# One edge column of each of five chunks fetched row by row by SyncE instead of by GpSimd's indirect gather

### What is the reference?

```python
zs = ZU[:, src, :]
zd = ZU[:, dst, :]
logits = (zs * zd).sum(-1) / scale
exp_l = jnp.exp(logits - seg_max[:, dst])
alpha = exp_l / (seg_sum[:, dst] + 1e-16)
weighted = alpha[..., None] * zs
agg = segment_sum(weighted, dst)
```

### What was edited?

The last column of each of the chunks 0 to 4 is no longer gathered by GpSimd. SyncE copies the five index columns, which lie across partitions, into rows of a new tile `row_i`. For a column it then reads the 128 indices into registers, 16 at a time, and issues one DMA per edge, 128 per column, whose source row is taken from a register. The fetch of chunk 0 stands ahead of the bias copies, that of chunk 1 behind the first `zd` load, and those of chunks 2 to 4 behind the store of the chunk two before, whose landing is waited for. VectorE waits for both kinds of rows.

```diff
+ROW_COLS = (1, 1, 1, 1, 1, 0)
+ROW_AT = [sum(ROW_COLS[:c]) for c in range(C + 1)]
+LOADS = 16
...
+            sp.wait_ge(src_in, EDGE_INC)
+            for c in range(C):
+                for n in range(ROW_COLS[c]):
+                    u, col = ROW_AT[c] + n, AT[c + 1] - ROW_COLS[c] + n
+                    sp.dma_start(row_i[u:u + 1, :], src_i[:, col:col + 1], allow_slow_non_contiguous=True).then_inc(row_i_in, 16)
+            row_regs = [sp.alloc_register(f"sp_row{k}") for k in range(LOADS)]
+
+            def fetch_rows(c):
+
+                for n in range(ROW_COLS[c]):
+                    u, col = ROW_AT[c] + n, SIZES[c] - ROW_COLS[c] + n
+                    for p in range(0, Q, LOADS):
+                        sp.load(row_regs, row_i[u:u + 1, p:p + LOADS])
+                        for k in range(LOADS):
+                            r = sp.snap(row_regs[k], min_val=0, max_val=N - 1)
+                            sp.dma_start(slot[c % 2][p + k:p + k + 1, col, 0:KR], zu_dram[bass.ds(r, 1), :]).then_inc(row_in[c], 16)
+
+            sp.wait_ge(row_i_in, 16 * ROW_AT[C])
+            sp.wait_ge(zu_stored, PART_INC * G)
+            fetch_rows(0)
             sp.wait_ge(bias_split, 1)
             for n in range(3):
                 sp.dma_start(bias3[n:n + 1, :], bias_parts[:, n, :]).then_inc(bias_in, 16)
-            sp.wait_ge(zd_scattered, 16 * T)
...
+            sp.wait_ge(zd_scattered, 16 * T)
             for c in range(C):
                 if c:
                     sp.wait_ge(zd_free, c)
...
                 if c >= 1:
                     store_states(c - 1)
+                    if c + 1 < C and ROW_COLS[c + 1]:
+                        sp.wait_ge(state_stored[c - 1], 16)
+                        fetch_rows(c + 1)
+                else:
+                    sp.wait_ge(hot_used, HCH)
+                    fetch_rows(1)
...
-                gather(c, 0, SIZES[c])
+                gather(c, 0, SIZES[c] - ROW_COLS[c])
...
-                dve.wait_ge(zs_in[c], 16 * n)
+                dve.wait_ge(zs_in[c], 16 * (n - ROW_COLS[c]))
+                if ROW_COLS[c] > 0:
+                    dve.wait_ge(row_in[c], 16 * Q * ROW_COLS[c])
```

More of the change, by code:

```diff
@@ L291, in build @@
         dst_i = sb("dst_i", [Q, EP], I32)
+        row_i = sb("row_i", [ROW_AT[C], Q], I32)
         dst_f = sb("dst_f", [Q, EP])
@@ L357, in build @@
         zs_in = [sem(f"zs_in{c}") for c in range(C)]
+        row_in = [sem(f"row_in{c}") for c in range(C)]
+        row_i_in = sem("row_i_in")
         exp_in, exp_done = sem("exp_in"), sem("exp_done")
@@ L483, in store_states @@
                 if c == C - 2:
-                    sp.wait_ge(zs_in[C - 1], 16 * SIZES[C - 1])
+                    sp.wait_ge(zs_in[C - 1], 16 * (SIZES[C - 1] - ROW_COLS[C - 1]))
                 sp.dma_start(st_v[:, AT[c] * SW:AT[c + 1] * SW], edge_buf[0:Q, c % 2, 0:SIZES[c] * SW]).then_inc(state_stored[c], 16)
+            sp.wait_ge(zd_scattered, 16 * T)
             for c in range(C):
@@ L568, in _ @@
                     in_=zu_sb[:, t, :], in_offset=None, bounds_check=E - 1, oob_is_err=False).then_inc(zd_scattered, 16)
-            gather(0, SCATTER_COL, SIZES[0])
+            gather(0, SCATTER_COL, SIZES[0] - ROW_COLS[0])
             pool.wait_ge(hot_used, HCH)
-            gather(1, 0, SIZES[1])
+            gather(1, 0, SIZES[1] - ROW_COLS[1])
             for c in range(2, C):
                 pool.wait_ge(state_stored[c - 2], 16)
-                gather(c, 0, SIZES[c])
+                gather(c, 0, SIZES[c] - ROW_COLS[c])
             pool.wait_ge(flat_done, 1)
```

### What did one profiled run look like?

How to read it: one execution, slowest core, us unless ns; L and a number is a source line. 1 busy time by engine, 2 the same in 40 slices (tenths; PEclk the granted TensorE clock), 3 DMA queues, 4 the chain that set the end, 5 groups by cost and what they waited for, 6 DMA issues and landing times.

```text
span 898.9 us, 9179 instructions
## 1 busy us (share of the span) xinstructions
PE 522.5 (58%) x2493; PEld 362.8 (40%) x2494; DVE 609.5 (68%) x1602; ACT 234.1 (26%) x522; POOL 578.3 (64%) x608
## 2 busy tenths in 40 slices
PE   7476739536840585736620278703894288888840
PEld 7476724313410234323310145502574276666630
DVE  6999953899953894869910999894568923333317
ACT  2205002041103110231000300411397143333324
POOL 1277777777777777777777777723710667777740
PEclk9755557657665665557555566856785589999985
DMA  7597103232411414123411414121173023323248
GB/s 172 156 355 266 26 25 114 60 94 82 164 26 26 150 26 164 27 45 130 164 26 26 143 27 165 26 104 48 29 247 138 13 80 97 94 91 96 95 131 353
DMA packets 46013, 96.71 MB, mean 108 GB/s; under 512 B 16680, under 2 KB 30201, under 8 KB 44570
## 3 DMA queue, kind: packets, MB, share of 16 engines
q1 hardware_dynamic: 21846, 65.38, 19.9%
q0 software_dynamic: 20384, 29.24, 13.7%
q10 hardware_dynamic: 3748, 1.70, 0.7%
HBM read 52.71 MB, written 44.52 MB: 108 GB/s over the span
## 4 chain that ended last, share of the span: by engine, by line
POOL 51%; issue 21%; DVE 13%; PE 7%; DMA 5%; ACT 2%; POOLq 0%; SPq 0%; DVEq 0%
POOL edge_buf L551 41%; POOL expert_rows L616 5%; POOL zd_rows L566 3%; POOL xn_grad L604 2%; DMA xn_grad<-xn_table,in_row 2%; DVE edge_buf L1486 2%; PE bank L1069 1%; PE bank L1136 1%; DVE stats L1177 1%; PE bank L1146 1%; DVE acc L1741 1%; DVE acc L1744 1%; DVE xT L1667 1%; DVE xT L1671 1%; PE bank L1033 1%
## 5 line engine op out<-in xcount | busy, mean ns | idle before, releaser
L551 POOL DMA_INDIRECT edge_buf<-zu_table,src_i x416 | 394.1, 947 | 126.9 <-issue 126.9
L968 PE MATMUL bank<-wkv,xT 128*125 128x512 f32 x100 | 81.1, 956 | 85.9 <-DVE hbuf L1347 84.8
L1011 PE MATMUL bank<-w_sb,hbuf 128*125 128x256 f32 x100 | 44.3, 588 | 89.4 <-DVE acc L1364 89.4
L1456 DVE TENSOR_TENSOR zd_buf<-bank,edge_buf 128x512 f32<-128x512 f32 (+1 forms) x54 | 33.6, 666 | 82.7 <-DMA edge_buf<-zu_table,src_i 80.7
L1705 DVE TENSOR_TENSOR zd_buf<-bank,hbuf 128x256 f32<-128x256 f32 x56 | 23.8, 425 | 80.0 <-PE bank L1146 80.0
L1486 DVE TENSOR_TENSOR_SCAN edge_buf<-bank,s_last,edge_buf 128x84 f32<-128x84 f32 (+1 forms) x272 | 74.3, 354 | 0.0
L1415 DVE TENSOR_TENSOR_SCAN zd_buf<-bank,z_last,zd_buf 128x84 f32<-128x84 f32 (+1 forms) x256 | 73.3, 366 | 0.0
L616 POOL DMA_INDIRECT expert_rows<-zd_buf,out_row x56 | 57.2, 1021 | 24.6 <-issue 14.6
L968 PEld LDWEIGHTS bank<-wkv,xT 128*125 128x125 f32 x100 | 25.7, 285 | 111.1 <-DVE hbuf L1347 86.1
L604 POOL DMA_INDIRECT xn_grad<-xn_table,in_row x56 | 55.0, 983 | 21.3 <-issue 16.1
L706 ACT ACTIVATE bank<-zd_buf 128x512 f32<-128x512 f32 (+1 forms) x54 | 31.0, 584 | 135.3 <-DVE zd_buf L1456 91.2
(11 more groups left out here) (384 smaller groups left out, 1118.2 us busy)
## 6 DMA issues: line engine op xcount, KB each, us to landing
zd_rows<-hbuf SPq DMA_DIRECT2D x1, 13312.0 KB, 47.0
edge_states<-edge_buf SPq DMA_DIRECT2D x4, 3024.0 KB, 9.9
zd_buf<-zd_rows SPq DMA_DIRECT2D x4, 2688.0 KB, 9.3
edge_buf<-zu_table,src_i POOLq DMA_INDIRECT x416, 2.5
edge_buf<-expert_rows SPq DMA_DIRECT2D x4, 1280.0 KB, 9.8
acc<-in_x SPq DMA_DIRECT2D x5, 560.0 KB
xn_table<-edge_buf SPq DMA_DIRECT2D x5, 560.0 KB
out<-acc SPq DMA_DIRECT2D x5, 560.0 KB
```

Of the source, the lines that this page charges most:

```text
L551: gp.indirect_dma_start(out=slot[c % 2][:, j, 0:KR], out_offset=None, in_=zu_dram, in_offset=bass.IndirectOffsetOnAxis(ap=src_i[:, AT[c] + ...
L968: mm(bank[t % 2][0:P, :], xT[:, c, t * P:(t + 1) * P], wkv[:, c, :], start=c == 0, stop=False)
L1011: mm(y_psum, hT[:, g % 2, m, u * P:(u + 1) * P], w2_sb[:, m, :], start=m == 0, stop=False)
L1456: v.tensor_tensor(zd[:, o:o + w, :], zd_piece[u % 2][0:Q, 0:w * KR].rearrange("p (j f) -> p j f", f=KR), st[:, o - z0:o - z0 + w, 0:KR], A ...
```

### How fast was the old version?

| item | value |
|---|---|
| median of three runs | 899.22 us |
| profiled execution, its own time / its span | 900.74 us / 898.9 us |
| GpSimd busy | 578.3 us (64%) |
| VectorE busy | 609.5 us (68%) |
| share of the chain that ended last, GpSimd edge gathers (L551) | 41% |
| issue on that chain, all lines | 21% |
| zero fill of `zd_rows`, issue to landing | 47.0 us |
| load of one chunk of `zd_buf`, issue to landing | 9.3 us |
| store of one chunk of `edge_states`, issue to landing | 9.9 us |

### Did it help?

The kernel now needs 0.76% less time.

The changed kernel takes 891.89 us (median of 13 runs, 890.18 to 897.11) against 899.06 us for the kernel before in the same comparison (13 runs). The ratio is 0.9924, with a 95% interval from 0.991 to 0.9937; that is 7.2 us less, and between 5.7 and 8.1 us less by the interval. The profiled execution has a span of 889.5 us, 9.4 us less than the one of before; 6.8 of these lie ahead of chunk 4's product and 2.6 behind it, where nothing was changed and where the kept executions of all kernels here differ by up to 3.6 us (330.7 to 334.3), so the medians and not the two spans give the gain.

The account below looks back on a forecast made before the run. GpSimd's descriptor issue was taken as the bound: five columns of 1.25 us take 6.3 us off 899.2 us, giving 892.9 us, plus 0.6 us for small losses. Prediction 893.5 us, range 892 to 930.

Parts of the forecast that it names:

- The bound and the sum: GpSimd's gathers, chunks 0 to 4: 1.25 us a column; the wait ahead of chunk 4 survives, so five columns bring 6.3 us.
- small losses: On the whole time: 0.6 us added to the 892.9 us left after the gain, with no place named.
- The cost of a row: On SyncE's row fetches: with the register work 0.55 us a row, some 70 us a column.
- three small DMAs: On SyncE before the change: issued in a row they took 1.89 us, 0.63 each; one alone takes 0.32 us.
- The slack: VectorE's gather waits: 80.7 us in all, 2.70 ahead of chunk 4; the other three, 26 us each on average, absorb SyncE's delays.
- The other side: On SyncE: a row costs 0.7 us or more, delays reach chunk 4, about 930 us; slower by over 0.2% had chance 0.44.
- break-even of about 82 us a column: On SyncE's five fetches: a column may last about 82 us, 0.64 us a row, before the gain is gone.

### Why was the prediction right, and where its sizes were off?

**The bound and the sum: right.** The prediction said that GpSimd's issue of gathers bounds this part, that a column costs 1.25 us, and that the wait for the last column ahead of chunk 4 survives, so that five columns bring 6.3 us. GpSimd issued 411 gathers at 1.25 us each, VectorE's wait ahead of chunk 4 was 1.92 us and still ended on the gather, and the product of that chunk started 6.8 us earlier. The main cause of the 7.2 us (5.7 to 8.1 by the interval) is this relief of GpSimd. It was shown from both sides: with SyncE fetching the rows into an unread tile while GpSimd gathered all 416 columns the kernel took 899.4 us, 0.9998 of the kernel before; with the five columns off GpSimd and each filled by a single DMA of fixed rows it took 891.43 us, 0.9927. The two intervals leave room for a cost or a gain of the row fetches and the moved bias copies of about 1 us, and none was seen.

**Where the middle lay.** The forecast of 893.5 us put 0.6 us of small losses on top of the sum. The prediction gave no reason for these losses and no run shows them, and the measured 891.89 us lies 1.6 us under the forecast and just under the low end of 892 us. The range was wide upward, where nothing happened, and too tight downward, where the sum of 6.25 us had only the kernel's own spread of a microsecond or two around it. The interval of the measured gain holds 6.25 us, so no further source has to be found for the 0.9 us between them.

**The cost of a row: a size that was a little high.** The estimate was 0.55 us a row and 70 us a column, drawn from three small DMAs at 0.63 us each and a lone one at 0.32 us. Measured were 0.495 us and 63 us. With the source row fixed in the program a row took 0.298 us, so the DMA itself resembles the lone one, and the register adds 0.2 us: eight loads of 1.23 us (9.8 us a column), 73 ns of address work a row (9.3 us), and 6 us that no record holds. The three small DMAs of 1.5 KB each were the wrong row to measure by: the estimate of 0.55 us lies below their 0.63 us although register work was still to be added to it. The prediction gave no split of it, so that it came within about a tenth of the measured 0.495 us is in part luck. The Trainium skill (DMA: Bandwidth & Descriptors, Latency and other measured facts) puts the floor of a `tensor_load` at about 600 ns. The loads of 16 registers here took 1.14 to 1.35 us, which is above that floor and so agrees with it.

**The slack: right in sum, wrong in its parts.** The prediction spread the other waits for gathers evenly, 26 us each. The trace of before has 25.0, 11.4 and 41.6 us ahead of chunks 1, 2 and 3. The first fetch began at 92.9 us and not near 85, as the five index copies took 10.8 us to issue. The bias copies came at 155.6 us, as said, and the first fill of VectorE 17 us late. What was left of the 25 us ahead of chunk 1 was 4.97 us. That one wait absorbed the whole delay: the waits ahead of chunks 2 and 3 (10.3 and 40.6 us after the change) had nothing to absorb, as the later fetches stand in gaps of SyncE. The fetch of chunk 4 ended at 502.2 us; the load of destination rows (`zd`) behind it landed some 9.3 us later, about 24 us before VectorE began the fill that needs it (536.0 us). The tightest gap was at chunk 3, where the load landed some 10 us before its fill (issued at 409.2, fill at 428.8 us).

**The other side: a real danger, not met.** A fetch that outlasts its gap was named as the way to a slower kernel. At 63 us a column it did not happen. With two columns a chunk it did: the kernel took 1157.67 us in one run, each chunk took 146.7 us at SyncE, and GpSimd waited 263.6 us for stores behind the fetches. The break-even of about 82 us a column that the prediction gave was only argued; the runs have 63 us, which is absorbed, and about 128 us a chunk, which is not. The chance of 0.44 for slower rested on not knowing the price of the register work, which no row of the kernel before contained.

### What carries over to other kernels?

An engine that is bound by issue can hand work to an idle queue even at a far worse price: a column costs 1.25 us on GpSimd and 63 us on SyncE, and the exchange still gains the full 1.25 us, as long as the work fits between that queue's other duties. The Trainium skill says of sharing DMAs among issuing engines that "it only saves sequencer issue time" (DMA: Bandwidth & Descriptors, Rules for kernel authors); issue time was what this kernel lacked. The traces agree: the gathers cost 1.25 us each with and without the row DMAs beside them, and five fewer of them let chunk 4 start 6.8 us earlier. Check the fit at each gap and not by a sum or mean of the waits, and expect the reverse to be steep: with two columns a chunk, each chunk took 146.7 us where it takes 104 us with one, and stores and loads that stood behind the fetches in program order stopped the engine that was relieved. Where between 63 and 128 us the fit ends was not measured.

### What did the runs show of the hardware that was not expected?

- A DMA of one 256-byte row with its source in a register costs SyncE 0.42 us in a run of rows, by (63.2 - 8 x 1.23) / 128, and 0.298 us with a fixed source; a DMA record itself is 225 ns long with the register and a median of 252 ns without it.
- A store of 3.1 MB that is issued right behind a `zd` load of 2.75 MB lands after 17 us, and after about 10 us when it stands alone. The rate is much the same: both together move 5.85 MB in 17.3 us (338 GB/s), and the store alone 3.1 MB in 9.9 us (313 GB/s).
- Sixteen registers loaded at once from a row in SBUF took 1.23 us on SyncE.
- The 640 row DMAs issued beside GpSimd's gathers changed neither their length (946 to 947 ns) nor the 0.30 us between them.
